# A node-pass loop of four tiles, an earlier first tile in the slice pass, and edge rows loaded before the sort's flag

**Trace summary.** The page is one execution under the profiler, slowest core; times in us unless marked ns, Lnnn a source line. Parts: engine busy times, 40 slices in busy tenths (PEclk is TensorE's granted clock), DMA queues, the critical chain, the costliest instruction groups (busy, mean ns, idle before and its releaser), DMA issues.

```text
span 5322.3 us, 95055 instructions
## 1 busy us (share of the span) xinstructions
PE 3964.0 (74%) x18399; PEld 2841.5 (53%) x18403; DVE 2575.4 (48%) x8120; ACT 1641.2 (31%) x3949; POOL 3342.4 (63%) x3577
## 2 busy tenths in 40 slices
PE   5999677777777777776999777777776666666688
PEld 3444555556655555555557544455554444444577
DVE  7888656666656666665884322222221111111655
ACT  0222122222200000000223444455544444444364
POOL 0111777777777777776101577777777777777666
PEclk8999889889989989998999888989888888887599
DMA  2343555555555555554224433333333333333456
GB/s 92 147 148 142 164 139 139 141 142 141 143 152 159 157 162 159 163 152 127 75 70 142 140 112 111 112 114 112 113 111 113 113 114 112 113 112 105 139 145 104
DMA packets 386690, 685.08 MB, mean 129 GB/s; under 512 B 95162, under 2 KB 261656, under 8 KB 379624
## 3 DMA queue, kind: packets, MB, share of 16 engines
q0 software_dynamic: 165984, 436.07, 29.3%
q10 hardware_dynamic: 135244, 125.67, 8.1%
q1 hardware_dynamic: 85372, 122.29, 7.4%
HBM read 559.47 MB, written 124.51 MB: 129 GB/s over the span
## 4 chain that ended last, share of the span: by engine, by line
POOL 48%; issue 26%; PE 16%; DMA 5%; DVE 3%; ACT 1%; POOLq 1%; ACTq 0%; SPq 0%; DVEq 0%
POOL arena L717 46%; PE bank L2130 7%; DMA arena<-y_table,arena 3%; PE bank L2348 2%; PE bank L2491 1%; POOL xn_by_expert L967 1%; PE bank L2298 1%; PE bank L2500 1%; PE bank L2041 1%; PE bank L2289 1%; PE bank L2360 1%; PE bank L2109 1%; DMA out_x<-arena 0%; ACT arena L1040 0%; POOLq L712 0%
## 5 line engine op out<-in xcount | busy, mean ns | idle before, releaser
L2147 PE MATMUL bank<-arena 128*128 x7040 | 2065.3, 446 | 1083.6 <-SPq L538 885.5
L2147 PEld LDWEIGHTS bank<-arena 128*128 128x128 f32 x7040 | 1489.1, 220 | 1543.1 <-issue 1320.2
L717 POOL DMA_INDIRECT arena<-y_table,arena x1564 | 1494.7, 956 | 483.7 <-issue 462.6
L717 POOL DMA_INDIRECT arena<-z_table,arena x1564 | 1479.0, 946 | 483.5 <-issue 473.1
L1515 DVE TENSOR_TENSOR acc<-acc,bank 128x256 f32 x880 | 368.3, 418 | 1214.7 <-PE bank L2147 1198.2
L1208 ACT ACTIVATE arena<-iota,dl_t 128x128 f32<-128x128 f32 x1768 | 558.6, 387 | 272.8 <-PE bank L2416 266.2
L1559 DVE TENSOR_SCALAR arena<-iota,dl_t,arena 128x128 f32<-128x128 f32 x1764 | 497.5, 359 | 61.0 <-DVE arena L1554 33.3
L1212 ACT ACTIVATE arena<-arena,ones 128x512 f32<-128x512 f32 x442 | 318.9, 722 | 311.1 <-PE bank L2147 273.3
L2130 PE MATMUL bank<-arena 128*128 128x512 f32 x784 | 383.6, 612 | 32.1 <-ACT arena L1040 30.3
L927 POOL TENSOR_TENSOR arena<-arena,mhalf 128x1 f32<-128x1 f32 x49 | 27.2, 555 | 467.3 <-DVE arena L1443 467.3
L1530 DVE TENSOR_SCALAR arena<-arena,node_at 128x512 bf16<-128x512 uint16 x443 | 167.1, 377 | 308.7 <-DMA arena<-dst_rows 298.4
(11 more groups left out here) (406 smaller groups left out, 5100.2 us busy)
## 6 DMA issues: line engine op xcount, KB each, us to landing
arena<-dst_rows ACTq DMA_DIRECT2D x444, 128.0 KB
y_table<-arena SPq DMA_DIRECT2D x49, 1024.0 KB, 4.2
arena<-xn_t ACTq DMA_DIRECT2D x196, 128.0 KB
arena<-y_table,arena POOLq DMA_INDIRECT x1564
arena<-z_table,arena POOLq DMA_INDIRECT x1564
arena<-xn_by_expert SPq DMA_DIRECT2D x112, 130.5 KB, 2.4
xn_t<-arena ACTq DMA_DIRECT2D x98, 128.0 KB
slice_weights_t<-arena ACTq DMA_DIRECT2D x49, 256.0 KB
```

The costliest lines, as they stand in the source:

```text
L717: pool.indirect_dma_start(out=ring[:, at_:at_ + C], out_offset=None, in_=table, in_offset=bass.IndirectOffsetOnAxis(ap=idx_s[:, k:k + 1], ...
L2147: last = mm(bank[h % 2][:, 0:C], lhs[:, j, :], rows_, start=j == 0, stop=j == GRP - 1)
```

**Starting point.**

| what | us |
|---|---|
| median of three runs | 5320.34 (5318.87 to 5322.96) |
| profiled execution, its own time | 5324.13 |
| span of that profile | 5322.3 |
| TensorE matmul busy | 3964.0 |
| VectorE busy | 2575.4 |
| GpSimd busy | 3342.4 |
| issue to landing of the larger store of the packed words | 4.8 |
| issue to landing of the edge rows' load | 6.0 |

**Reference program.**

```python
edge_index = jnp.stack([src, dst])
xn = _layernorm(x, axis=-1)
x = x + _L0_gnn_ref(xn, W, W_root, bias, edge_index, edge_type_8) + _L0_mix_ref(xn[None], ...)[0]
x = x + _L0_ffn_ref(_layernorm(x, axis=-1)[None], ...)[0]
xn = _layernorm(x, axis=-1)
x = x + _L1_gnn_ref(xn, src, dst, ...) + _L1_mix_ref(xn[None], ...)[0]
x = x + _L1_ffn_ref(_layernorm(x, axis=-1)[None], ...)[0]

# inside _L0_ffn_ref: temp is clipped, and the slice weights are a softmax of a projection
slice_weights = jax.nn.softmax((x_mid @ W_slice + b_slice) / temp, axis=-1)
```

**Modification.** There are three parts. The loop of the node pass gets a body of four tiles: tiles 2 to 45 are 11 iterations, and the last three tiles are written out; the loads of the slice pass use the same generator. The load of the edge rows waits for the store of the words, not for the outcome of the order check; where a sort is needed, GpSimd loads the rows again, and VectorE now waits for the outcome before it uses the rows. In the slice pass VectorE updates, measures and scales tile 0 before it makes the slice weights.

```diff
@@ node_tiles
-            with eng.Fori(1, NT // 2) as i:
-                yield 2 * i, 0, i
-                yield 2 * i + 1, 1, i
-            yield NT - 1, 0, NT // 2
+            with eng.Fori(1, (NT - 5) // 4 + 1) as i:
+                for j in range(4):
+                    yield 4 * i - 2 + j, j % 2, 2 * i - 1 + j // 2
+            for t in range(NT - 3, NT):
+                yield t, t % 2, t // 2
@@ block.sync
-            sp.wait_ge(*upto("words_final", 1))
+            sp.wait_ge(*upto("words_out", 32))
             full = words[0:TB * P * P, :].rearrange("(b t e) o -> t b (e o)", t=P, e=P)
             sp.dma_start(r_word.rearrange("t (b e) -> t b e", b=TB), full).then_inc(sem("rows_in"), 16)
@@ block.gpsimd
             with pool.If(unsorted > 0):
+                pool.wait_ge(*upto("rows_in", 16))
                 pool.wait_ge(*upto("q_posi", 1))
...
+                again = words[0:TB * P * P, :].rearrange("(b t e) o -> t b (e o)", t=P, e=P)
+                pool.dma_start(r_word.rearrange("t (b e) -> t b e", b=TB), again).then_inc(sem("rows_again"), 16)
+                pool.wait_ge(*upto("rows_again", 16))
             pool.nop().then_inc(sem("words_final"), 1)
@@ block.vector
             dve.wait_ge(*upto("rows_in", 16))
+            dve.wait_ge(*upto("words_final", 1))
@@ block.vector, slice pass
-            dve.wait_ge(*upto("wl_mm", 4))
-            chain(dve.tensor_copy(rtemp_b, bank[2][:, 0:8]))
...
+            def slice_weights():
+
+                dve.wait_ge(*upto("wl_mm", 4))
+                chain(dve.tensor_copy(rtemp_b, bank[2][:, 0:8]))
...
             for (t, s, n), (tb, sb_, nb), (t_, s_, n_), _ in deep():
                 if tb is not None:
...
+                    if tb == 0:
+                        slice_weights()
```

More of the change, by code:

```diff
@@ L1687, in _ @@
             dve.wait_ge(*upto("rtemp", 2))
-            dve.wait_ge(*upto("wl_mm", 4))
-            chain(dve.tensor_copy(rtemp_b, bank[2][:, 0:8]))
[L1690 to L1695, removed]
+            def slice_weights():
+                dve.wait_ge(*upto("wl_mm", 4))
+                chain(dve.tensor_copy(rtemp_b, bank[2][:, 0:8]))
+                for k in range(KC):
+                    dve.tensor_tensor(heads(w_log[:, k, :]), heads(bank[k][:, :]), rtemp_b.unsqueeze(2).broadcast_to([P, 8, 64]), ALU.mult).then_inc(sem("w_log"), 1)
+                chain(dve.tensor_tensor(b_log, bank[3][0:3, :], bslice8, ALU.add))
+                chain(dve.tensor_tensor(heads(b_log), heads(b_log), rtemp_b[0:3, :].unsqueeze(2).broadcast_to([3, 8, 64]), ALU.mult))
+                split3(b_log3, b_log, part3).then_inc(sem("w_log"), 1)
+                split3(bout3, bout_r, part3[:, 0:C]).then_inc(sem("w_log"), 1)
             for (t, s, n), (tb, sb_, nb), (t_, s_, n_), _ in deep():
```

**Estimate beforehand.** TensorE was taken to bound the node pass, VectorE's wait for edge rows the start, and the first tile's work the slice pass start. Terms of 1, 2.3 and 1.5 us summed to 4.8 us less: 5315.5 us, range 5303 to 5325.

**Outcome.** Change in run time: -0.15%.

The median went from 5321.05 to 5313.41 us (20 runs each): the ratio is 0.9985, with a 95% interval of 0.9978 to 0.9992, that is 4 to 12 us less. The profiled execution of after took 5314.78 us, its span is 5313.0.

A forecast was written before the change was run, and what follows sets the result against it.

The forecast's parts named there:

- Loop: Node pass, bound by TensorE: twelve of 23 loop ends go; between nothing and 5 us, counted as 1 us.
- Early edge rows: Kernel start: rows loaded without the flag end VectorE's 2.33 us wait, so the chain shortens by 2.3 us.
- Slice tile: Slice pass: first tile's work falls largely under the wait for the weights' matmuls; its load may end late; 1.5 us.
- Being slower by refetched code or dearer loop starts: Longer body makes an engine refetch code, or remaining loop starts cost 1.15 us: 7 us more, 5324 us; slower 0.10.

**Why the prediction was right or wrong.**

The forecast was 4.8 us less (5315.5 us); 7.6 us less (5313.41) was measured, inside the range given, and the interval of the ratio reaches from 4 to 12 us less. The main causes, as far as the runs show them, are shorter register loads in the node pass (2.4 us) and the first slice tile worked under the weights' matmuls (2.0 to 2.6 us where the clocks are alike). That the total came so near is in part luck: two terms were too small, and one seems to have been too large.

- **Loop, 1 us forecast, 2.4 measured.** That TensorE bounds the node pass, and that the gaps between its tiles are its own sequencer's, was right. The forecast named the load of the window values, waits and the loop's branch; only the first makes gaps. The window values are nine numbers that TensorE loads into registers for each tile. With each tile's values moved to a multiple of 16 bytes, and the loop of two tiles kept, these loads took about 0.84 us, all gaps went and the kernel took 5289.01 us, 37 less. What failed is the pricing of the gaps by their place in the loop: four tiles in a row had gaps of 1.15, 0.67, 0 and 0.70 us, and the forecast set the 1.15 and the 0, which stand at an iteration's start, against the 0.67 and 0.70 in its middle. They hang on the tile's number: with a body of four the 1.15 and the 0 stand on the same tiles. The aligned kernel has no gap at any loop start (TensorE busy 391.00 of 391.00 us), so the branch costs TensorE nothing there. The Trainium skill's page "Runtime: NRT & Kernel Launch", section "Instruction fetch mechanics", says that a taken branch stalls when its target isn't in the window of fetched code; TensorE shows no such stall in that node pass. The gain of the loop is of another kind and was mis-sized: with the loop of four alone the slow loads took 2.31 instead of 2.38 us and the pass was 2.5 us shorter. With only the last tiles written out the loads stayed at 2.38 us and the pass was within 0.3 us of before. Why a body of four makes a load 0.06 us shorter is not shown.
- **Early edge rows, 2.3 us forecast, about 1 hinted at.** Loaded without waiting for the outcome of the order check, the rows are there in time, as forecast: VectorE starts on the rows 2.1 us earlier. That the chain after it shortens by as much did not hold in the profiles, for between the tables and the node pass TensorE works at a granted clock of 0.50, the lower of its levels, until the clock rises. In the changed kernel the first 38 selection matmuls began at 67.66 instead of 69.51 us but took 9.41 instead of 8.22, and the third tile of the node pass started at 114.11 us instead of 114.12. With the early rows alone the third tile started at 114.34 us; the time was 0.9999 of before (0.9990 to 1.0008), which excludes neither 0 nor 2.3 us. The Trainium skill's page "TensorE: Matmul & The Clock Gate", section "Part 1: The HAM clock gate", says that the lower rate is the default and activity releases it. The trace of before agrees: the clock fell to 0.50 near 54 us, when TensorE had stood idle since 49.9 us, and rose to 1.00 near 71 us, when TensorE was at work. How much the part is worth on average is not settled. Leaving out the runs with TensorE work added, the first projection matmul started between 93.7 and 96.0 us in seven profiles without early rows and at 93.2 and 93.4 in two with them, 1.5 us earlier in the mean; by the third tile 0.9 us of that is left (four profiles against two). That hints at about 1 us.
- **Slice tile, 1.5 us forecast, 2.0 to 2.6 measured.** Right in its mechanism, with the caveat that the tile's own load may come late, and too small in size. With the first tile put ahead of the weights alone, the time from the issue of the first loads to TensorE's transposes fell from 14.27 to 12.31 us; the tile's own load, which came late, cost 0.6 us of what could be had. In the changed kernel it took 13.27 us, only 1.0 less than in the profile of before, as there the weights' 16 matmuls ran at the lower clock (3.53 instead of 2.02 us). In two profiles of the old order they ran at the lower clock too, and there it took 15.8 us; set against these, the gain is 2.6.
- **Being slower by refetched code or dearer loop starts** did not come: the gap at the loop's start stayed at 1.16 us, and TensorE's idle time before the projection matmuls fell from 32.1 to 29.7 us.
- **The sum.** 2.4, 2.0 to 2.6 and about 1 make 5.4 to 6 us, within the interval of the measured 7.6. The times of the three parts alone agree with that without proving it: their medians lay 3.6 (loop), 2.8 (edge rows) and 2.3 us (slice tile) below before, but each interval includes no change. The rest isn't placed. In the profiles the last stage (from the last gather to the end), which the change doesn't touch, is 385 to 388 us with the loop of four and 389 to 393 without; yet with the window values at multiples of 16 bytes the loop of four moved the median by 0.7 us only. That one is open.

**What to carry to other kernels.**

A gap put down to an event that had ended long before can be the engine's own sequencer; look for its register loads and their durations before touching the loop. When several small tables are read into registers tile by tile, see whether the gaps repeat with the tile's number, and try starting each tile's values at a multiple of 16 bytes, which was worth 37 us here. A lead won ahead of TensorE work at the lower clock may vanish or grow, so judge it over several executions, and compare profiles whose clock there is alike.

**What the runs showed of the hardware that was not expected.**

At the kernel's start the granted clock rose at different moments in executions whose code was the same up to there: near 71.1 us in the kernel before and near 73.7 with the loop of four alone, where the third tile of the node pass started at 116.16 us instead of 114.12. At the start of the slice pass the same 16 matmuls took 2.02 us in eight profiles, of the old order and the new, and 3.43 to 3.57 in three.
